# Parts stored once and broadcast on the load, keys prepared earlier, and full-width products for the causal maxima

**Profile.** One profiled execution on the slowest core, in us unless ns is written; L12 is line 12 of the kernel. 1 busy time (PEld: TensorE's weight loads), 2 busy tenths in 40 slices (PEclk: granted clock), 3 DMA queues, 4 the chain that ended last, 5 costly groups with the idle time before them and its releaser, 6 DMA issues. The chain is left out here.

```text
span 2813.4 us, 60471 instructions
## 1 busy us (share of the span) xinstructions
PE 2047.8 (73%) x15467; PEld 897.6 (32%) x15467; DVE 1814.8 (65%) x6236; ACT 1537.5 (55%) x2969; POOL 1231.5 (44%) x2050
## 2 busy tenths in 40 slices
PE   3888888888888888888878788888871111499960
PEld 1233222223323333322222222232221111488850
DVE  3787778787778787666667666666633333466656
ACT  1687777777777776755556555555551111244423
POOL 1354445454445444433334333333323555355556
PEclk9999999999999999977789778888875555699985
DMA  4344434443344444332233322333205000332224
GB/s 115 96 104 106 110 105 126 102 108 105 104 105 104 105 121 98 79 80 62 65 71 90 79 62 65 70 88 76 63 17 173 31 31 29 95 113 94 72 71 143
DMA packets 246413, 248.53 MB, mean 88 GB/s; under 512 B 21750, under 2 KB 216136, under 8 KB 245896
## 3 DMA queue, kind: packets, MB, share of 16 engines
q1 hardware_dynamic: 236968, 225.80, 31.9%
q0 software_dynamic: 9088, 18.89, 2.0%
HBM read 130.95 MB, written 115.20 MB: 87 GB/s over the span
## 5 line engine op out<-in xcount | busy, mean ns | idle before, releaser
L615 ACT ACTIVATE probs<-score_b 128x640 f32<-128x640 f32 (+4 forms) x2048 | 1113.2, 568 | 663.6 <-PE score_b L470 380.2
L742 DVE CUSTOM_DVE_ANT_0 junk<-score_a,decay 128x512 bf16<-128x512 f32 x1024 | 683.5, 686 | 235.2 <-PE score_a L447 217.9
L447 PE MATMUL score_a<-near 48*128 48x512 bf16 (+3 forms) x1552 | 569.1, 379 | 234.9 <-DVE maxima L742 162.7
L488 PE MATMUL heads_sum<-probs,values 128*9 128x256 f32 (+3 forms) x6144 | 567.3, 475 | 0.1
L447 PEld LDWEIGHTS score_a<-near 48*128 48x128 bf16 x1552 | 146.2, 95 | 801.8 <-DVE maxima L742 563.6
L742 DVE CUSTOM_DVE_ANT_0 junk<-score_a,causal 128x128 bf16<-128x128 f32 (+3 forms) x528 | 252.5, 488 | 211.0 <-PE score_a L447 187.0
L470 PE MATMUL score_b<-near 51*128 51x512 bf16 (+3 forms) x1024 | 315.3, 351 | 83.1 <-ACT probs L615 79.8
L868 POOL TENSOR_SCALAR_AFFINE_SELECT probs<-probs 128x512 f32<-128x512 f32 x256 | 163.2, 637 | 444.5 <-ACT probs L615 444.3
L861 POOL TENSOR_SCALAR_AFFINE_SELECT probs<-probs 128x512 f32<-128x512 f32 x256 | 175.6, 686 | 375.1 <-ACT probs L615 375.0
L464 PE MATMUL score_b<-near 51*128 51x128 bf16 (+3 forms) x1024 | 307.5, 309 | 2.9 <-ACT probs L615 1.4
L466 PE MATMUL score_b<-far 51*128 51x512 bf16 (+3 forms) x1024 | 296.3, 304 | 0.0
(11 more groups left out here) (200 smaller groups left out, 3154.3 us busy)
## 6 DMA issues: line engine op xcount, KB each, us to landing
near<-split_terms SPq DMA_DIRECT2D x128, 384.0 KB, 8.1
split_terms<-parts SPq DMA_DIRECT2D x96, 384.0 KB, 3.1
split_terms<-parts SPq DMA_DIRECT2D x96, 256.0 KB, 3.1
far<-split_terms SPq DMA_DIRECT2D x256, 96.0 KB, 2.5
split_terms<-parts SPq DMA_DIRECT2D x96, 128.0 KB, 3.4
rows<-gathered_rows SPq DMA_DIRECT2D x39, 264.0 KB, 2.7
x_in<-in_x SPq DMA_DIRECT2D x32, 256.0 KB, 3.3
rows<-returned_rows SPq DMA_DIRECT2D x32, 256.0 KB, 3.4
```

What stands on the lines that cost most here:

```text
L447: nc.tensor.matmul(ps[:, 0:keys], head_rows(par, Q_UP, h, TERM_ROWS)[:, P * qt:P * (qt + 1)], head_rows(par, K_DOWN, h, TERM_ROWS)[:, 0:ke ...
L488: last = nc.tensor.matmul(heads_sum[32 * j:32 * j + HD + 1, first:end], values[par][:, kt, HEADS_PER_GROUP * g + j, :], probs[:, slot, at: ...
L615: nc.scalar.activation(probs[:, u, 0:wide], score_b[u % 2][:, first:first + wide], ACT.Exp).then_inc(b_exped, 1)
L742: nc.vector.tensor_tensor_reduce(out=junk[:, u % 4, 0:keys], in0=ps[:, 0:keys], in1=table, scale=1.0, scalar=NEG, op0=op, op1=ALU.max, acc ...
```

**Old kernel.**

| | before |
|---|---|
| median of 3 runs | 2804.13 us (2803.92 to 2813.94) |
| the profiled execution | 2815.17 us, span 2813.4 us |
| TensorE matmuls busy | 2047.8 us, 73% |
| VectorE busy | 1814.8 us, 65% |
| ScalarE busy | 1537.5 us, 55% |
| GpSimd busy | 1231.5 us, 44% |
| mean granted TensorE clock | 0.849 of full speed |

**Task.**

```python
# layer 1 ("decayed"): x is 16 x 512 x 128
q = x @ Wq; k = x @ Wk; v = x @ Wv
latent = (k + v) @ W_down_kv
k, v = latent @ W_up_k, latent @ W_up_v
scores = clip(q k^T / sqrt(128)) * exp(-1e-4 * |i - j|)
x = x + layernorm(softmax(scores) @ v @ Wo)      # attention of layernorm(x)
# layer 2 ("causal"): x = layernorm(x) going in
q, k = rope(rmsnorm(x) @ wq), rope(rmsnorm(x) @ wk)
scores = where(j > i, -inf, q k^T / sqrt(8))
h = x + softmax(scores) @ v @ wo
y = h + moe(rmsnorm(h), top 2 of 8 experts)      # then layernorm and a residual
```

**Modification.** The three parts of each tensor are stored once, in a smaller tensor, and each stack is put together by the load, which reads one part for several terms; a dimension's eight heads lie together, so the columns of four weight matrices and the tables of the rotation are reordered on the host. The far stacks (for the keys after the query in the decayed layer) have two buffers and are loaded for the next sequence as a whole, no longer group by group. Normalisation, projections and splits of the next sequence stand earlier in the units: the causal keys' products at units (group 1, unit 3) and (1, 5) instead of (1, 14) and (2, 2), the last causal split begins at (1, 8) instead of (2, 7). The residual has a buffer of its own, and the result is stored from ScalarE's queue instead of SyncE's. In the causal layer the products for the maxima cover all 512 keys; VectorE still reads only those up to the diagonal block.

```diff
@@ -38,8 +38,8 @@
...
-Q_RUNS = [(0, 3, 0), (3, 5, 0), (5, 6, 0)]
-K_RUNS = [(0, 3, 0), (3, 5, 1), (5, 6, 2)]
+Q_RUNS = [(0, 3, 0), (3, 5, 1), (5, 6, 2)]
+K_RUNS = [(0, 3, 0), (3, 5, 0), (5, 6, 0)]
 TERM_ROWS = TERMS * HD
 MAX_ROW = TERM_ROWS
 ROWS = TERM_ROWS + 3
...
@@ -49,16 +49,16 @@
...
 STACKS = {DECAYED: [Q_UP, Q_DOWN, K_DOWN, K_UP], CAUSAL: [Q_UP, K_DOWN]}
-SPLIT_AT = {DECAYED: [(1, 6), (1, 9), (2, 2), (2, 6)], CAUSAL: [(1, 12), (2, 7)]}
+SPLIT_AT = {DECAYED: [(1, 0), (1, 3), (1, 6), (1, 9)], CAUSAL: [(1, 4), (1, 8)]}
...
 MAX_TURN_AT = {DECAYED: 7, CAUSAL: 6}
-TURN_AT = {DECAYED: (0, 15), CAUSAL: (1, 1)}
-QUERIES_AT = {DECAYED: (1, 3), CAUSAL: (1, 4)}
-NEAR_LOADS = 4
-FAR_LOADS = 4
+TURN_AT = {DECAYED: (0, 12), CAUSAL: (0, 13)}
+QUERIES_AT = {DECAYED: (0, 14), CAUSAL: (0, 15)}
+STACK_LOADS = 2 * len(Q_RUNS)
+KEYS_AT = {DECAYED: (1, 1), CAUSAL: (1, 3)}
 MAX_LOADS = {DECAYED: 4, CAUSAL: 2}
 PREP_CHAIN = {DECAYED: 2, CAUSAL: 3}
 
...
@@ -161,7 +161,7 @@
...
         near = [sb(f"near{i}", [P, 2, PAIRS, SEQ], BF16) for i in range(2)]
-        far = sb("far", [P, 2, PAIRS, SEQ], BF16)
+        far = [sb(f"far{i}", [P, 2, PAIRS, SEQ], BF16) for i in range(2)]
...
@@ -179,7 +179,7 @@
...
         y = sb("y", [P, QT, D])
-        residual = x_in
+        residual = sb("residual", [P, QT, D])
...
@@ -328,39 +328,24 @@
...
             def store_parts(p, kind, par, i):
-
                 wait_apart(sp, sp_passed, part2_ready, tensors_before(p, kind) + i + 1)
-                k = STACKS[kind][i]
-                dst = t["scratch"][par, k].rearrange("h d n s -> (h d) n s")
-                for first, end, part in Q_RUNS if k in (Q_UP, Q_DOWN) else K_RUNS:
-                    n = end - first
-                    src = parts[:, i, 0:n, :] if k in (Q_UP, Q_DOWN) else \
-                        parts[:, i, part:part + 1, :].to_broadcast([P, n, SEQ])
-                    sp.dma_start(dst[:, first:end, :], src).then_inc(parts_stored, 16)
-
-            def load_stack(par, k, p0, p1, signal):
-                src = t["scratch"][par, k].rearrange("(c e) d n s -> e (d n) c s", e=2)
+                sp.dma_start(t["scratch"][par, STACKS[kind][i]].rearrange("n r s -> r n s"), parts[:, i, :, :])\
+                  .then_inc(parts_stored, 16)
+
+            def load_stack(par, k, signal):
+
+
                 for odd in range(2):
-                    sp.dma_start(stacked(par, k, odd, TERM_ROWS)[:, p0:p1, :], src[odd, :, p0:p1, :])\
-                      .then_inc(signal, 16)
-
-            def load_near(p, kind, par):
-                wait_apart(sp, sp_passed, parts_stored, 48 * (tensors_before(p, kind) + len(STACKS[kind])))
-                wait_apart(sp, sp_passed, b_scored, 64 * (p - 1))
-                load_stack(par, Q_UP, 0, PAIRS, near_loaded)
-                load_stack(par, K_DOWN, 0, PAIRS, near_loaded)
-
-            def load_far(b, g, par):
-                wait_apart(sp, sp_passed, b_scored, 64 * (b - 1) + UNITS * (g + 1))
-                wait_apart(sp, sp_passed, far_loaded, 16 * FAR_LOADS * (GROUPS * b + g))
-                load_stack(par, Q_DOWN, 2 * g, 2 * g + 2, far_loaded)
-                load_stack(par, K_UP, 2 * g, 2 * g + 2, far_loaded)
+                    src = t["scratch"][par, k, :, HALF * odd:HALF * (odd + 1), :].rearrange("n (d c) s -> n d c s", d=HD)
+                    for first, end, part in Q_RUNS if k in (Q_UP, Q_DOWN) else K_RUNS:
+                        n = end - first
+                        read = src[part:part + 1].to_broadcast([n, HD, PAIRS, SEQ]) if k in (Q_UP, Q_DOWN) else src[0:n]
+                        sp.dma_start(stacked(par, k, odd, TERM_ROWS)[HD * first:HD * end, :, :], read).then_inc(signal, 16)
 
             def body(b, par, ka, kp, kn):
                 p, q = b + 1, b - 1
                 if kn:
                     wait_apart(sp, sp_passed, xn_ready, p)
-                    wait_apart(sp, sp_passed, y_ready, b - 1)
                     if kn == CAUSAL and decayed:
                         wait_apart(sp, sp_passed, y_stored, 16 * (p - decayed + 1))
                     src = t["x"][p] if kn == DECAYED else t["x1"][p - decayed]
@@ -371,44 +356,34 @@
                     sp.dma_start(shrink[:, :], t["sines"]).then_inc(rope_loaded, 16)
                 if kp:
                     load_max_rows(scored(b, 0, par, ka, kp))
-                if ka == DECAYED:
-                    load_far(b, 1, par)
                 if kn == CAUSAL:
                     wait_apart(sp, sp_passed, xn_ready, p + 1)
                     sp.dma_start(t["ln_x1"][p - decayed].rearrange("(t p) d -> p t d", p=P), xn[:, :, :])\
                       .then_inc(ln_stored, 16)
                 if ka:
                     load_max_rows(scored(b, 1, par, ka, kp))
-                if ka == DECAYED:
-                    load_far(b, 2, par)
+                if kn:
+                    for i in range(len(STACKS[kn])):
+                        store_parts(p, kn, 1 - par, i)
                 if kp:
-                    if kn:
-                        wait_apart(sp, sp_passed, xn_ready, p + 1)
                     wait_apart(sp, sp_passed, y_ready, q)
                     if kp == CAUSAL:
                         wait_apart(sp, sp_passed, ln_stored, 16 * (q - decayed + 1))
                     src = t["x"][q] if kp == DECAYED else t["ln_x1"][q - decayed]
                     sp.dma_start(residual[:, :, :], src.rearrange("(t p) d -> p t d", p=P))\
                       .then_inc(residual_loaded, 16)
-                n = len(STACKS[kn]) if kn else 0
-                for i in range(n // 2):
-                    store_parts(p, kn, 1 - par, i)
+                if kn:
+                    wait_apart(sp, sp_passed, b_scored, 64 * b)
+                    wait_apart(sp, sp_passed, parts_stored, 16 * (tensors_before(p, kn) + len(STACKS[kn])))
+                    load_stack(1 - par, Q_UP, near_loaded)
+                    load_stack(1 - par, K_DOWN, near_loaded)
                 if ka:
                     load_max_rows(scored(b, 2, par, ka, kp))
-                for i in range(n // 2, n):
-                    store_parts(p, kn, 1 - par, i)
-                if ka == DECAYED:
-                    load_far(b, 3, par)
-                if kn:
-                    load_near(p, kn, 1 - par)
+                if kn == DECAYED:
+                    load_stack(1 - par, Q_DOWN, far_loaded)
+                    load_stack(1 - par, K_UP, far_loaded)
                 if ka:
                     load_max_rows(scored(b, 3, par, ka, kp))
-                if kn == DECAYED:
-                    load_far(p, 0, 1 - par)
-                if kp:
-                    wait_apart(sp, sp_passed, y_ready, q + 1)
-                    dst = t["x1"][q] if kp == DECAYED else t["h"][q - decayed]
-                    sp.dma_start(dst.rearrange("(t p) d -> p t d", p=P), y[:, :, :]).then_inc(y_stored, 16)
 
             run_stream(sp, body)
             wait_apart(sp, sp_passed, y_stored, 16 * batches)
...
@@ -442,8 +417,8 @@
...
                 if g == 0 and u == 0:
-                    pe.wait_ge(near_loaded, 16 * NEAR_LOADS * (b + 1))
-                keys = SEQ if kind == DECAYED else P * (qt + 1)
+                    pe.wait_ge(near_loaded, 16 * 2 * STACK_LOADS * (b + 1))
+                keys = SEQ
                 nc.tensor.matmul(ps[:, 0:keys], head_rows(par, Q_UP, h, TERM_ROWS)[:, P * qt:P * (qt + 1)],
                                  head_rows(par, K_DOWN, h, TERM_ROWS)[:, 0:keys], start=True, stop=True)\
                   .then_inc(a_scored, 1)
...
@@ -455,8 +430,8 @@
...
                     pe.wait_ge(max_rows_loaded, max_loads(b, g, kind))
-                    if kind == DECAYED:
-                        pe.wait_ge(far_loaded, 16 * FAR_LOADS * (GROUPS * b + g + 1))
+                    if kind == DECAYED and g == 0:
+                        pe.wait_ge(far_loaded, 16 * 2 * STACK_LOADS * (b + 1))
...
@@ -537,17 +512,17 @@
...
                               .then_inc(q_made, 1)
-                        if (g, u) == (1, 8) and kn == CAUSAL:
+                        if (g, u) == (1, 1) and kn == CAUSAL:
                             take_bank(qrot_taken, p - decayed + 1)
-                            nc.tensor.matmul(bank[:, :], wq_rot[:, :, :].rearrange("p h d -> p (h d)"), x_t[:, :],
+                            nc.tensor.matmul(bank[:, :], wq_rot[:, :, :, :].rearrange("p e d c -> p (e d c)"), x_t[:, :],
                                              start=True, stop=True).then_inc(qrot_made, 1)
-                        if (g, u) == (1, 14) and kn:
+                        if (g, u) == KEYS_AT.get(kn):
                             take_bank(k_taken, p + 1)
                             nc.tensor.matmul(bank[:, :], wk[kn][:, :], x_t[:, :], start=True, stop=True)\
                               .then_inc(k_made, 1)
-                        if (g, u) == (2, 2) and kn == CAUSAL:
+                        if (g, u) == (1, 5) and kn == CAUSAL:
```

(67 more changed lines are left out.)

3 lines of the change are left out of this document (2 added, 1 removed).

**Effect.** New time over old: 1.2457, so slower.

| | before | after |
|---|---|---|
| median | 2805.13 us (4 runs) | 3497.51 us (4 runs, 3480.49 to 3511.26) |
| ratio | | 1.2457, interval 1.2382 to 1.2532 |
| span of the profiled execution | 2813.4 us | 3509.5 us |
| decayed layer, from VectorE's first reduction to the causal layer's first | 1087 us | 1481 us |
| causal layer, from VectorE's first reduction to its last | 932 us | 1217 us |

The kernel is 25% slower; the forecast was 2700 us. Both layers lost: the decayed one 394 us, the causal one 285 us. The experts, behind both, take 739 and 740 us. The stage times come from the starts of VectorE's reductions; these are the lines of after, then those of before (minimum/median/maximum in ns, then first and last start in us).

What follows compares the result with a forecast made beforehand. It took TensorE's wait for stacked terms and the half clock after it, in the causal layer, as the bound: 203 us back, 92 us of columns added, sum -111, taken as -104 us; 2700 us, 2635 to 2790.

Steps and rivals of the forecast that it cites:

- land well before the sequence turns: Causal layer: keys prepared some twelve products earlier let the stacked terms arrive in time, removing TensorE's wait once a sequence.
- the price of the wait: Causal layer: without the wait the clock mostly stays up, giving back at most 0.198 us a product, 203 us.
- The wide products: Causal products for the maxima: added columns cost 5.8 us a sequence, 92 us in all if none is hidden.
- Denser use of the one shared bank: Set, with half-clock stretches, against columns hidden behind ScalarE waits; together they move -111 us to -104 us.
- stretches that still run at half clock: TensorE still at 0.50 clock at times; part of the allowance that takes -111 us to -104 us.
- The named way to the other side: Decayed layer: tighter preparation or whole far stack stalls TensorE, +203 us there, 2903 us in all; slower 0.09.
- the causal gain: Causal layer: at most 203 us back from removing the wait, less up to 92 us for added columns.

Runs made afterwards that it cites:

- the narrow kernel: The changed kernel with its loads' eight dimensions outermost and the causal products for the maxima ending at the diagonal block again: 3124.54 us, ratio 1.1102.

**Why the prediction was wrong.**

**The main cause.** The change lost 692 us, and 403 of them by the shape of its loads. Their outermost step goes over the terms, 3, 2 or 1 of them. In a hole of the causal stage, with hardly anything but such loads in flight, the DMA engines were busy for 0.20, then 0.13, at the end 0.06 of their time (stretches of 2 us), about what three, two and one of sixteen engines make. With the eight dimensions outermost instead, at the same bytes and the same number of DMAs, the share was about 0.5 and the kernel took 3094.79 instead of 3497.51 us. With six terms stored as before the change, so that a load has 48 rows outermost, it reached 1.15. The Trainium skill says why in "DMA: Bandwidth & Descriptors", section "Why a DMA increments its semaphore by 16 and not by 1": a DMA runs on the largest number of engines, up to 16, that divides the slowest dimension of both sides. The shares here, of three to one, of eight and of all sixteen engines, agree with that.

**The step that failed: what the loads cost others, put at nothing.** The prediction had the terms, loaded with a broadcast, "land well before the sequence turns", and the loads had no other price in its sum. They did land in time: TensorE's wait for the stacked terms, which the prediction meant to remove, was gone from the causal stage. I asked only when the loads' own reader comes, not how long the new loads run or what else goes through that queue. The rows with the maxima, 6 KB a load, are needed once a group, and SyncE issues them right behind the loads: TensorE waited 460.2 us for them, up to 18.2 us at a time. It is the order on the queue that makes the rows wait: issued from ScalarE's queue, with the loads as slow as before, they cost TensorE 3.1 us; but the next x, still behind the loads, then held VectorE up for 140.4 us, ScalarE stood for 280.1 us, which I put down to the issuing, and the kernel still took 3437.91 us. The Trainium skill, "DMA: Bandwidth & Descriptors", section "Queues, rings and completion order", has each engine consume a ring's descriptors in order; the waits agree. What I could have worked from stood in the profile of before, 384 KB a load of the near stack and 8.1 us to landing, and in the diff, whose loads begin with 3, 2 or 1.

**The clock: the price of the wait was mis-sized.** Before the change TensorE waits at the turn of every sequence and then runs at 1.2 GHz for a while. A product of the causal stage took 0.926 us on average and 0.728 us in a stretch at full clock, and I took the whole difference, 0.198 us on each of 1024 products or 203 us, for the price of that wait. No run gave it back. With six terms stored, early preparation and the loads behind the rows, the waits for the terms in the causal layer fell from 36.2 to 3.4 us, next to none for the rows was left, and the layer took 929 us instead of 932, with the wide products in it; its clock was 0.87 instead of 0.82. With the wide products alone it took 896 us at 0.89 although the wait stayed (these clocks are over the whole layer). What the removal of the wait is worth by itself no run shows. In the changed kernel the clock turned against the forecast: there were more holes, and it was 0.82 instead of 0.97 in the decayed layer (100 to 1500 us, against 100 to 1100 us before) and 0.75 instead of 0.81 in the causal one. With the dimensions outermost the waits for rows fell by 329 us (460.2 to 131.3) and the time by 403, and the clock rose to 0.90 and 0.82; I put the difference down to that, which no run tried alone.

**The wide products: wrong sign.** I charged 92 us for them. Alone, in the kernel before, they made it faster: 2776.7 us, ratio 0.9878 (0.981 to 0.9947), with the causal clock at 0.88 instead of 0.81. I had taken the columns' price at full clock, and against it only that some columns hide behind waits, though the profile showed the stage at half clock for some 30 us after a wait. Why the clock rises was not shown beyond this: more columns between the same waits, and a higher granted clock. Of the parts of the change they are the only one that was tried alone, and it pays.

**"Denser use of the one shared bank": mis-sized.** Together with stretches that still run at half clock I allowed 7 us for it, net of the columns that hide (104 us of gain taken instead of 111). The change normalises, projects and splits the next sequence earlier, close together in the first two groups. These places cost 129 us by themselves: with the terms stored as before and the loads issued behind the rows, the kernel took 3012.33 us with early preparation and 2883.18 with the old places. In the causal layer of the changed kernel TensorE's waits for the shared bank come to 73.7 us, against 26.5 before the change. The larger part of the 129 us, 105, falls on the decayed layer, which I had left unchanged. There the turn of x waits for VectorE, 1.3 us at a time, and the clock is 0.88 instead of 0.93; this does not add up to 105 us, and the rest is not explained.

**The named way to the other side came true in part, and larger.** I had named tighter preparation or the far stack, stalling TensorE in the decayed layer as the near stack does in the causal one: 203 us there, 2903 us in all, with the causal gain kept. The decayed layer lost 394 us and the causal gain did not come. TensorE stalled there for 220.4 us, by the trace not for the far stack itself but for the rows issued behind it; tighter preparation had its share too. A chance of 0.09 was low for loads whose new shape I had not costed.

**What stays open.** Loads ahead of the rows cost 101 us even with 48 rows outermost (3113.07 against 3012.33). Late preparation with a whole far stack (2883.18) still takes 106 us more than the kernel before with wide products (2776.7). That difference belongs to the far stack loaded whole and late, the residual's buffer or the store from ScalarE, which were not tried one by one. The trace shows two things there: holes of 10 us at the loop's jump while the far stack is loading, 32 us more in all, and VectorE waiting 51.7 us, instead of 1.3, for the next x behind that stack. In the changed kernel itself the holes stay at 3.4 us, so they do not explain its loss. These differences were measured in kernels that store six terms; that they add up the same way in the changed kernel is not shown.

**What to carry to other kernels.**

When a load changes shape, read the outermost step of both its sides before its bytes: here 3, 2 or 1 instead of 8 cost 403 us, and the busy share of the DMA engines in the stretch shows it at once. Then list everything that is issued on the same queue behind it and when each is due; here transfers of 6 KB behind 1.5 MB cost TensorE 460.2 us. Where holes bring the clock down, judge added matmul columns by a run, for their price at full clock may have the wrong sign, as it had here. And what a wait costs in clock is not the whole distance from the mean to the best stretch: that distance holds every other wait of the stage too.

**What the runs showed of the hardware that was not expected.**

- The wait of all engines at the loop's jump was longer when bulk loads were in flight: 10.2 us at the longest with the whole far stack loading just then (DMA share about 1.15), 3.5 us with the same stack loaded earlier. The Trainium skill, "Runtime: NRT & Kernel Launch", section "Instruction fetch mechanics", has a taken branch outside the fetched pages wait for a DMA fetch. That this fetch shares engines with the loads is what the two numbers suggest; no run shows it directly.
- Fewer columns can keep TensorE busy longer: 719.57 us at a clock of 0.73 against 699.59 us at 0.82, in 900 us of the causal stage, although the narrow kernel got through fewer products there.
